# The quantising scale of a ternary feed-forward, moved from VectorE to ScalarE in a pipelined last layer

## The diff under test

The first pass of `quantised` is done by ScalarE, as an activation Identity with the row's scale as its scale and a constant column (`round_up`, set once to the rounding constant) as its bias, in place as before. VectorE waits for it by a new semaphore (`bit_scaled`) and makes the second pass as before; ScalarE waits for the scale by another (`bit_clipped`). The new step has four places in ScalarE's list, one for each sequence of a group.

```diff
+        round_up = take(1)
...
-             "bit_down")
+             "bit_down", "bit_clipped", "bit_scaled")
...
                 dve.tensor_scalar(bit_clip[:, col], bit_clip[:, col], bit_rms[:, col], QMAX, ALU.mult, ALU.mult)\
-                    .then_inc(o.sem, o.one())
+                    .then_inc(S["bit_clipped"], 1)
 
             def quantised(g, j):
-                inner, col = bit_in[:, j % 2, :], slice(j, j + 1)
-                dve.wait_ge(o.sem, o.now())
-                dve.tensor_scalar(inner, inner, bit_clip[:, col], ROUND, ALU.mult, ALU.add).then_inc(o.sem, o.one())
-                dve.wait_ge(o.sem, o.now())
+                inner = bit_in[:, j % 2, :]
+                dve.wait_ge(S["bit_scaled"], g * GB + (j + 1))
                 dve.tensor_scalar(bit_inq[:, j % 2, :], inner, ROUND, None, ALU.subtract).then_inc(S["bit_inq_ready"], 1)
...
+                dve.memset(round_up, ROUND).then_inc(o.sem, o.one())
...
+            def inner_scaled(g, j):
+                inner = bit_in[:, j % 2, :]
+                act.wait_ge(S["bit_clipped"], g * GB + (j + 1))
+                act.activation(inner, inner, ACT.Identity, bias=round_up, scale=bit_clip[:, j:j + 1])\
+                    .then_inc(S["bit_scaled"], 1)
...
                 when(gate, k - 2, 0)
+                when(inner_scaled, k - 3, 3)
                 when(squared, k - 2, 0)
...
                 when(lin_queries, k, 1)
+                when(inner_scaled, k - 2, 0)
                 when(mem_turned, k - 1)
...
                 when(gate, k - 2, 2)
+                when(inner_scaled, k - 2, 1)
                 when(lin_values, k, 0)
...
                 when(gate, k - 2, 3)
+                when(inner_scaled, k - 2, 2)
                 when(lin_gates, k, 1)
```

## The program it belongs to

```python
def activation_quant(x, num_bits=8):
    qn = -2 ** (num_bits - 1)
    qp = 2 ** (num_bits - 1) - 1
    xf = x.astype(jnp.float32)
    s = qp / jnp.clip(jnp.max(jnp.abs(xf), axis=-1, keepdims=True), EPS, None)
    return (jnp.clip(jnp.round(xf * s), qn, qp) / s).astype(x.dtype)
...
h = jax.nn.silu(bit_linear(x, w_gate)) * bit_linear(x, w_up)
h = rms_norm(h, ln_weight)
return bit_linear(h, w_down)
```

## Where the time went without the edit

| | before |
|---|---|
| time, median of 3 runs | 2176.74 us (2173.16 to 2176.82) |
| time of the profiled execution | 2180.07 us |
| span of the profile | 2178.3 us |
| TensorE matmuls busy | 1721.9 us (79%) |
| VectorE busy | 1453.5 us (67%) |
| ScalarE busy | 862.5 us (40%) |
| GpSimd busy | 609.5 us (28%) |

### Its profile

How to read it: one execution, slowest core, us unless ns; L and a number is a source line. 1 busy time by engine, 2 the same in 40 slices (tenths; PEclk the granted TensorE clock), 3 DMA queues, 4 the chain that set the end, 5 groups by cost and what they waited for, 6 DMA issues and landing times.

```text
span 2178.3 us, 32383 instructions
## 1 busy us (share of the span) xinstructions
PE 1721.9 (79%) x11002; PEld 1285.1 (59%) x11002; DVE 1453.5 (67%) x2617; ACT 862.5 (40%) x1906; POOL 609.5 (28%) x591
## 2 busy tenths in 40 slices
PE   3673677889996799999999997895114999977874
PEld 1352365557673388887888884474112788745542
DVE  7996568499996565655565656798875422237886
ACT  2330017378883233332233330485221344334443
POOL 0132113233322354544445441231114300012111
PEclk8775789999997699999999998998556899988986
DMA  6000000000000234343333410000002000010000
GB/s 264 0 1 0 5 0 1 20 29 0 0 1 32 53 109 111 106 113 101 84 114 105 111 50 0 3 2 25 0 0 78 1 0 0 2 76 1 10 10 20
DMA packets 25962, 89.20 MB, mean 41 GB/s; under 512 B 5348, under 2 KB 5862, under 8 KB 23974
## 3 DMA queue, kind: packets, MB, share of 16 engines
q1 hardware_dynamic: 25894, 88.31, 13.5%
HBM read 85.16 MB, written 2.62 MB: 40 GB/s over the span
## 4 chain that ended last, share of the span: by engine, by line
PE 63%; DVE 19%; issue 9%; ACT 6%; POOL 3%; DVEq 0%; DMA 0%; POOLq 0%; ACTq 0%; SPq 0%
PE ps L1831 17%; PE ps L1844 8%; PE ps L324 5%; PE ps L1015 5%; PE ps L2150 4%; PE ps L2131 4%; PE ps L1046 3%; PE ps L1024 3%; ACT WORK L1188 2%; PE ps L1065 2%; DVE h L254 1%; PE ps L1422 1%; PE ps L675 1%; DVE stats L243 1%; PE ps L308 1%
## 5 line engine op out<-in xcount | busy, mean ns | idle before, releaser
L1831 PE MATMUL ps<-hT_all,moe_cut 128*128 x1536 | 381.9, 398 | 0.0
L1831 PEld LDWEIGHTS ps<-hT_all,moe_cut 128*128 128x128 f32 x1536 | 281.8, 189 | 62.2 <-issue 3.0
L1188 ACT ACTIVATE WORK<-WORK 128x64 f32<-128x64 f32 (+1 forms) x896 | 250.7, 363 | 18.1 <-DVE WORK L1103 18.0
L1868 POOL TENSOR_TENSOR moe_cut<-bits,ones 128x512 fp32r<-128x512 f32 (+1 forms) x128 | 138.6, 1082 | 286.7 <-PE ps L1844 197.3
L1844 PEld LDWEIGHTS ps<-moe_cut,moe_in_cut 128*128 128x128 f32 x1536 | 199.6, 188 | 14.0 <-DVE moe_in_cut L1725 2.9
L1844 PE MATMUL ps<-moe_cut,moe_in_cut 128*128 128x256 f32 x1536 | 202.6, 281 | 2.5 <-DVE moe_in_cut L1725 2.5
L1725 DVE TENSOR_TENSOR moe_in_cut<-WORK,moe_in_cut 128x512 fp32r<-128x512 f32 x128 | 143.7, 1122 | 87.9 <-ACT moe_in_cut L1763 87.9
L1015 PE MATMUL ps<-WORK 128*128 128x512 f32 x320 | 169.2, 615 | 11.5 <-POOL WORK L1234 8.9
L1718 DVE TENSOR_TENSOR WORK<-WORK 128x512 f32<-128x512 f32 x128 | 88.7, 693 | 129.4 <-ACT WORK L1761 129.4
L1763 ACT CAST moe_in_cut<-WORK 128x512 fp32r<-128x512 f32 x128 | 79.4, 621 | 204.8 <-DVE WORK L1722 204.8
L282 POOL TENSOR_TENSOR veps<-mv,epsilons 128x4 f32<-128x4 f32 x44 | 21.4, 487 | 493.3 <-DVE mv L247 493.0
(11 more groups left out here) (362 smaller groups left out, 3679.7 us busy)
## 6 DMA issues: line engine op xcount, KB each, us to landing
WORK<-moe_wT SPq DMA_DIRECT2D x128, 256.0 KB, 4.0
bits<-moe_weights SPq DMA_DIRECT2D x64, 384.0 KB, 4.3
WORK<-w_in SPq DMA_DIRECT2D x4, 1024.0 KB, 6.9
LATE<-w3f SPq DMA_DIRECT2D x1, 3072.0 KB, 13.0
ctx<-ctx_in SPq DMA_DIRECT2D x1, 2048.0 KB, 17.2
LATE<-f SPq DMA_DIRECT2D x1, 2048.0 KB, 22.4
ctxT<-ctxT_in SPq DMA_DIRECT2D x1, 2048.0 KB, 30.2
out<-x SPq DMA_DIRECT2D x4, 512.0 KB, 2.6
```

Of the source, the lines that this page charges most:

```text
L1188: ins = act.activation(row_of, row_of, ACT.Exp, bias=att_max[:, k % 4, a:a + 1])
L1831: ins = pe.matmul(ps[:, bank, :], cut[:, a, first:first + P], hT_parts[b][:, c, bass.ds(at, N)], start=(c == 0 and (a, b) == (0, 1)), stop ...
L1868: pool.tensor_tensor(high, moe_slot[n][:, part], ones[:, 0:1].to_broadcast([P, width]), ALU.mult)\
```

## On the chip

Run time stayed within half a per cent, down by 0.4%.

The kernel takes 2167.71 us with the change (median of 7 runs, 2166.22 to 2169.84) and 2176.74 us before (2173.16 to 2183.07 in 7 runs): 9.0 us less, ratio 0.996 with a 95% interval of 0.9946 to 0.9974.

The account below looks back on a forecast made before the run. The prediction took the last 200 us as short steps of all engines chained one after another. Gains of 4.0 and 1.3 us, less 0.5 us of losses, made 4.8 us less: 2172.0 us, between 2168.8 and 2176.5.

Parts of the forecast that it names:

- The mechanism: In ten of twelve chain places the Identity runs in the shadow of VectorE's next work, so the whole 0.67 us goes.
- strongest way to the other side: ScalarE, in order, reaches the Identity only when VectorE already waits: all twelve in series, 12 x 0.4 us, 2181.5 us.
- The late places: Six places after 2109 us, where a bare chain passes the gain on: 6 x 0.67 = 4.0 us less.
- half of the early gain: Four places before 2109 us, TensorE busy 36 to 45 us of each slot: half credited, 1.3 us less.
- what lies between the places: Stretches between the twelve places: the forecast's sum has no term for them.
- The small terms: Two losing places: the third group's first sequence, about 0.1 us, and the very last, 0.4 us more; 0.5 us together.

## Review

### Why the prediction was wrong

The direction was right and the size was not: 4.8 us less were forecast, 9.0 us were measured (2176.74 to 2167.71 us), outside the range of 2168.8 to 2176.5.

**The main cause.** VectorE's first quantising pass, 0.67 us, left the chain of waits, because ScalarE's Identity runs while VectorE still has other work, such as the product of the next sequence. Of the twelve places (a place is one sequence of one group) where the pass stood on the chain, nine gained 0.69 or 0.70 us each, one gained 0.48 us and two cost 0.70 us together: 6.03 us net. About 0.8 us more came from VectorE's second pass, which in the nine places now starts while the operation ahead of it ends, and about 2.0 us net from elsewhere, nearly all of it TensorE running at its higher clock for more of its work. Together that is 8.87 us, from the turn of the linear attention's norm in slot 2 to the end of the last addition (184.29 to 175.42 us by the two traces).

**The mechanism was foreseen, and it held in nine places of the ten.** The forecast said that the scale is ready long before the scaled tile is needed, so that the Identity lies in the shadow of VectorE's next work, in ten of the twelve places. For the third sequence of the last group the trace after shows it: the Identity runs from 2147.82 to 2149.05 us and the product from 2147.95 to 2149.23, and the second pass follows. With the Identity moved behind a square in ScalarE's list for two of the four sequences of each group, and the same work on every engine, the kernel took 2184.09 us, 0.2% slower than before (ratio 1.002, 1.0008 to 1.0033). So the gain is the position of the Identity, and not the work taken off VectorE. The forecast's strongest way to the other side was that ScalarE gets to the Identity only when VectorE already waits. That run shows it in seven of the twelve places, and the change avoids it by its four places in ScalarE's list.

**The late places came out as sized, in part by luck.** Six places after 2109 us were put at 4.0 us; they gave 3.94 us. Five gave 0.69 or 0.70 us, a little more than the 0.67 us forecast, as a handover of 0.02 us went with the pass. The sixth, the first sequence of the last group, gave only 0.48 us: the gate ahead of the Identity ends late there, and the Identity stands on the chain for 1.14 us.

**The step that failed first: half of the early gain.** The forecast credited the four early places with half, 1.3 us, because TensorE was said to be busy 36 to 45 us of each slot. (In the three stretches in which these places lie, of 52, 51 and 47 us, it was busy 45.3, 42.8 and 30.2 us.) The trace shows 2.79 us: each passed on its 0.70 us. The busy share of a whole slot did not tell this. In three of the places the chain goes on to TensorE's turn of the quantised tile, ahead of which TensorE stood idle for 2.40 to 2.98 us; in the fourth it stays on VectorE. With the Identity in the first two groups alone the same four places gave 2.8 us, and the stretch became 4.62 us shorter with what TensorE's clock added.

**The step that was missing: what lies between the places was put at nothing.** The forecast took the passes as the only thing that changes; 2.84 us came from the rest. About 0.8 us of that is the second pass, which took 0.60 or 0.61 us on the chain and not 0.69 or 0.70. The larger error is the other 2.0 us: TensorE's durations were taken as fixed, and more of its matmuls ran at 2.4 GHz where they had run at 1.2. The largest piece, 1.46 us, lies behind the last sequence of the first group. A stall of 2.40 us was followed there by 29 matmul instructions at a granted clock of 0.71, in 5.92 us from the second pass to the next long group of matmuls; with the pass gone the stall was 1.61 us, the clock 1.00 and the time 4.37 us. The same stretch took 5.92 to 5.97 us in the three traces of kernels that keep the pass there, and 4.36 or 4.37 us in the four traces of kernels that move it in the order of the change. The Trainium skill, page "TensorE: Matmul & The Clock Gate", section "HAM oscillation — how this bites in real kernels", tells of a kernel whose waits for a DMA, of about 3 to 5 us, throttle the engine again, so that the next tile starts slow. The stall here, 2.40 us, is shorter, and the first eight matmuls behind it still ran at full speed (0.62 us in both kernels): the trace agrees only in that the longer stall went with the lower clock.

**The small terms.** The two losing places were put at 0.1 and 0.4 us and cost 0.22 and 0.48 us, since the Identity takes 1.23 us and not the 1.06 us of the Square that stood for it. The Square has an immediate scale, the Identity a scale and a bias from columns; no run varies these operands alone. By the Trainium skill, page "ScalarE: Activation LUTs", section "What ACT_TABLE_LOAD costs", an activation with immediates takes 186 ns and 0.833 ns for each element, and each column operand adds about 93 ns: an estimate of 1.22 us here, with which the measured 1.233 us agrees.

The sum again, in the order of the forecast: 3.94 (for 4.0) + 2.79 (for 1.3) - 0.70 (for 0.5) + 2.84 (for nothing; about 0.8 second pass and 2.0 mainly TensorE's clock) = 8.87 us.

**What stays open.** What the clock gives can't be added up place by place. With the Identity in one place alone, behind which the clock had risen from 0.71 to 1.00, the place gained its 2.2 us, yet the kernel was no faster (ratio 1.0007, 0.9994 to 1.002): TensorE ran at its lower clock in other places further on, one stretch of the same work going from a granted clock of 1.00 to 0.87. Nor does the length of a stall alone decide. In the kernel before, a stall of 2.98 us was followed by eight matmuls in 1.03 us in one place and in 0.62 us in another. Behind the second sequence of the first group, 0.65 us came from the clock as well, but a kernel that keeps the pass there, with the Identity in the last two groups alone, had most of it after the same stall of 2.98 us: so how much of this part the change causes isn't known. For the whole change the outcome is steady, 175.42 us in both traces of the changed kernel; but which later bursts a shift in time slows, no run here lets one foretell.

### What to carry to other kernels

An operation that is slower on another engine (1.23 us against 0.745 us) can still be worth moving, if that engine has its input early and is free while the first one does other work: compare the time from input ready to result needed with the slower duration, place by place, and set its position in the other engine's list accordingly. Here a place behind one square, in two of four steps, turned a gain of 0.4% into a loss of 0.2%. When a stall of TensorE is on the chain, its shortening can count in full though the engine is busy for most of the stage, as it did here in three places; and look at the granted clock of the burst behind it, which can be worth more than the step itself (1.5 us beside 0.7 us in one place here). A gain by the clock at one place should be checked on the whole kernel, as it can be given back at another.

### What was not expected of the hardware

- The Identity with a scale and a bias from columns took 1.233 us on a tile of 128x1024 f32, where a Square with an immediate scale took 1.058 us on the same tile.
- Behind the last sequence of the first group, four traces with a stall of TensorE of 1.60 or 1.61 us had a granted clock of 1.00, and three with a stall of 2.39 or 2.40 us had 0.71, with 1.5 us more of matmul time. In other places stalls of the same length, 2.98 us, were followed by matmuls at either level.
- Two executions of the changed kernel on two occasions had the same 175.42 us from the turn to the end, with all the changes of the clock in it.
